# Shared-expert weight loads issued by ScalarE instead of SyncE

## What was changed

ScalarE (`act`) issues the loads for the coming steps right behind the high parts of `hs` in each shared step; SyncE (`sp`) keeps only the first three loads. The waits and the amount loaded are as before.

```diff
+        def load_sgu(eng, n):
+            if n:
+                eng.wait_ge(s("sgu_lo"), n)
+            eng.dma_start(sraw_gu[:], io["moe_sgu"][n % SH_CHUNKS]).then_inc(s("sraw_gu"), 16)
+
+        def load_sd(eng, n):
+            if n:
+                eng.wait_ge(s("sd_lo"), n)
+            eng.dma_start(sraw_d[:], io["moe_sd"][n % SH_CHUNKS]).then_inc(s("sraw_d"), 16)
...
         @block.sync
...
-            load_sgu(0)
-            load_sd(0)
+            load_sgu(sp, 0)
+            load_sd(sp, 0)
...
-            load_sgu(1)
+            load_sgu(sp, 1)
             for kind, n in items:
-                if kind == "S":
-                    if n + 2 < N_SH:
-                        load_sgu(n + 2)
-                    if n + 1 < N_SH:
-                        load_sd(n + 1)
-                elif kind == "R" and n == -1:
+                if kind == "R" and n == -1:
...
-                elif n > CMB:
+                elif kind == "F" and n > CMB:
                     store_x(n - 1)
...
         @block.scalar
...
                     hs_split(n)
+                    if n + 2 < N_SH:
+                        load_sgu(act, n + 2)
+                    if n + 1 < N_SH:
+                        load_sd(act, n + 1)
```

More of the change, by code:

```diff
@@ L2813, in _ @@
             tile_owner = {}
[L2815 to L2823, removed]
             def owner_of(i):
```

## The program it belongs to

```python
shared = jnp.einsum('ti,hi->th', jax.nn.silu(x @ sh_gate_w.T) * (x @ sh_up_w.T), sh_down_w)
logits = x @ router_weight.T
probs = jax.nn.softmax(logits.astype(jnp.float32), axis=-1)
top_v, top_i = jax.lax.top_k(probs, TOP_K)
top_v = top_v / top_v.sum(axis=-1, keepdims=True)
...
for e in range(E):
    gu = x @ gate_up_proj[e].T
    gate, up = (gu[:, :I_MOE], gu[:, I_MOE:])
    cur = jax.nn.silu(gate) * up @ down_proj[e].T
    out = out + cur * combine[:, e:e + 1]
out = out + jax.nn.sigmoid(x @ shared_gate_w.T) * shared
...
x = x + _layernorm(_L1_ffn_ref(_layernorm(x, axis=-1), ...), axis=-1)
```

## Baseline

| | |
|---|---|
| Median of the runs | 2107.44 us |
| The profiled execution's own time | 2104.56 us |
| Its span in the profile | 2102.8 us |
| TensorE busy | 1973.7 us, 94% of the span |
| VectorE busy | 1491.9 us, 71% |
| ScalarE busy | 1179.2 us, 56% |
| GpSimd busy | 755.9 us, 36% |
| Granted TensorE clock, mean | 0.982 |
| `sraw_gu` loads, all from SyncE's queue | 44 of 512 KB |
| `sraw_d` loads, all from SyncE's queue | 44 of 256 KB |

### One profiled run, no edit

The page is one execution under the profiler, slowest core; times in us unless marked ns, Lnnn a source line. Parts: engine busy times, 40 slices in busy tenths (PEclk is TensorE's granted clock), DMA queues, the critical chain, the costliest instruction groups (busy, mean ns, idle before and its releaser), DMA issues. The chain is left out here.

```text
span 2102.8 us, 33161 instructions
## 1 busy us (share of the span) xinstructions
PE 1973.7 (94%) x10142; PEld 1663.6 (79%) x10142; DVE 1491.9 (71%) x3538; ACT 1179.2 (56%) x2962; POOL 755.9 (36%) x1072
## 2 busy tenths in 40 slices
PE   7999999989999999999999999859999999999996
PEld 6677777778788888888888888648788889987775
DVE  7788655897677676677676678875377778774664
ACT  6752221676666666666666666533376777773332
POOL 3441000575545555555545556630600000001442
PEclk9999999999999999999999999979999999999998
DMA  7343010244000000000000000122799999984552
GB/s 258 127 139 124 26 35 26 91 137 144 21 12 20 10 21 10 20 10 0 30 0 20 30 1 21 66 80 81 261 332 323 316 329 314 321 285 153 170 191 100
DMA packets 82632, 244.82 MB, mean 116 GB/s; under 512 B 10800, under 2 KB 11440, under 8 KB 80592
## 3 DMA queue, kind: packets, MB, share of 16 engines
q1 hardware_dynamic: 77376, 226.46, 31.2%
q0 software_dynamic: 5120, 16.78, 2.3%
HBM read 207.81 MB, written 45.61 MB: 121 GB/s over the span
## 5 line engine op out<-in xcount | busy, mean ns | idle before, releaser
L952 POOL TENSOR_SCALAR att_pr<-att_pr,rec_ri 128x384 f32<-128x384 f32 (+2 forms) x256 | 137.3, 549 | 245.4 <-DVE rec_ri L1446 245.4
L282 PE MATMUL l_xp<-att_w_hi,xT_hi 128*128 128x512 f32 x512 | 206.1, 403 | 18.1 <-ACT att_qkv L1991 10.5
L282 PE MATMUL l_xp<-att_w_hi,xT_lo 128*128 128x512 f32 x512 | 203.9, 398 | 0.0
L282 PE MATMUL l_xp<-att_w_lo,xT_hi 128*128 128x512 f32 x512 | 203.9, 398 | 0.0
L2020 ACT ACTIVATE att_pr<-att_pr,rec_nb,rec_r 128x384 f32<-128x384 f32 (+2 forms) x256 | 168.0, 659 | 38.1 <-DVE rec_nb L1417 38.0
L1991 ACT ACTIVATE att_qkv<-l_xp 128x512 f32<-128x512 f32 x128 | 76.3, 596 | 189.2 <-PE l_xp L282 176.1
L2924 POOL DMA_INDIRECT y<-moe_rows,moe_slotA x16 | 16.0, 1000 | 412.4 <-DMA moe_rows<-moe_lo_f 409.3
L2013 ACT ACTIVATE att_pT_hi<-l_out 128x768 fp32r<-128x768 f32 (+2 forms) x128 | 93.7, 732 | 102.5 <-PE l_t L282 101.7
L956 POOL TENSOR_TENSOR att_rot<-att_rot,att_rot 128x384 f32<-128x384 f32 x128 | 129.4, 1011 | 21.3 <-DVE att_rot L1440 21.3
L282 PEld LDWEIGHTS l_xp<-att_w_hi,xT_hi 128*128 128x128 f32 x512 | 97.1, 190 | 47.5 <-POOL att_w_lo L924 10.4
L1401 DVE TENSOR_TENSOR att_q_lo<-l_xp,att_q_hi 128x256 fp32r<-128x256 f32 x128 | 54.0, 422 | 111.2 <-ACT att_k_hi L1998 111.2
(11 more groups left out here) (326 smaller groups left out, 6649.4 us busy)
## 6 DMA issues: line engine op xcount, KB each, us to landing
y<-in_moe_rt SPq DMA_DIRECT2D x59, 704.0 KB, 6.3
y<-in_moe_rt SPq DMA_DIRECT2D x39, 768.0 KB, 6.2
moe_sraw_gu<-in_moe_sgu SPq DMA_DIRECT2D x44, 512.0 KB
moe_sraw_d<-in_moe_sd SPq DMA_DIRECT2D x44, 256.0 KB
moe_xs<-in_zeros SPq DMA_DIRECT2D x39, 256.0 KB, 7.6
moe_lo_f<-moe_xs SPq DMA_DIRECT2D x39, 256.0 KB, 6.5
moe_rows<-moe_lo_f SPq DMA_DIRECT2D x39, 256.0 KB, 6.3
att_raw_w<-in_qkv_w SPq DMA_DIRECT2D x8, 1024.0 KB, 4.7
```

Source lines behind the costliest of these rows:

```text
L282: mm = pe.matmul(out, lhsT, rhs, start=(i == 0), stop=(i == len(terms) - 1))
L952: pool.tensor_scalar(p, p, ri[:, j % 2, g:g + 1], 1.0, ALU.mult, ALU.mult).then_inc(sa("p"), 1)
```

## Measured

The edit hardly moved the run time (-0.36%).

The changed kernel takes 2099.87 us (median of 12 runs) against 2107.64 us before (12 runs): ratio 0.9964, 95% interval 0.9953 to 0.9976, some 7.8 us less. The profiled execution took 2098.78 us with a span of 2097.0 us, 5.8 us under the span of before; mean granted TensorE clock 0.982 in both.

A forecast was written before the change was run, and what follows sets the result against it. The last stage was held bound by weight loads queued behind SyncE's store waiting for GpSimd. Some 8 us gained there, 10 x 0.4 less about 2 lost in first steps, 1 or 2 from clock: about 8 less, 2099 us, range 2089 to 2113.

The forecast's parts named there:

- The store's wait as the bound: Last stage: SyncE's store of finished rows waits for GpSimd, 92.3 us, and the weight loads queue behind it in order.
- the gain of the last stage: Last stage: a step falls from 9.38 to about 8.8 us, gaining 14 x 0.6, some 8 us.
- The total: Whole kernel: about 8 us less, 2099 us, range 2089 to 2113; chance of faster 0.62.
- that 8.8: Last stage: length of a shared step in us, with the load estimated to land in 4.5 us.
- a load landing 4.5 us after the high parts end: Last stage: estimated load time; one landing in 4.1 us would be free between high parts' end and split.
- the two it named: Loads on the chain of the kernel before, said to take 3.87 and 5.29 us.
- The first shared steps: First shared steps, bound by TensorE: the new loop may cost 10 x 0.4 us, about 2 us of it hidden.
- 2 us of slack: First shared steps: slack that gate products have, hiding about 2 us of the 10 x 0.4 us cost.
- The routed tiles: Routed steps, three to a shared one: loads have ample time, ScalarE's extra issues cost nothing on the path.
- Clock: Granted clock: fewer pauses may return 1 or 2 us.
- The other side, 2116 us: Late loads take 5.29 us everywhere: steps 9.5 us, last stage gains nothing, first steps lose 10 x 1.1 minus 2; slower 0.18.

## Review

### Why the prediction was right, and where it was not

In the last stage a shared step is counted from ScalarE's high parts of the hidden values `hs` to the next ones. In between ScalarE's split writes the high parts of the next raw weights and VectorE's split their low parts. Before and after the change a calm step takes 8.30 to 8.44 us, a slow one 9.8 us or more.

**Main cause.** Before the change, the weight load of the next shared step stood in SyncE's list behind the store of a finished row tile, which waits for GpSimd's addition, and behind the residual load. In five slow steps it was issued 1.3 to 2.0 us after ScalarE's high parts began. Moving only that store and residual load one tile later, with all weight loads left on SyncE, brought the kernel from 2105.8 to 2093.9 us, so these two transfers ahead of the load were the cost. With ScalarE issuing the loads in the last stage alone the kernel took 2098.4 us, in the first stages alone 2106.8 us. With ScalarE's loads held back only until GpSimd's addition had ended, as SyncE's store was, it took 2101.4 us: most of the gain stayed. With them held back until SyncE had issued store and residual load, it took 2105.4 us, against 2104.7 us of the kernel before in the same set of runs. So the gain is the earlier moment of issue in the last stage.

**The store's wait as the bound, and the gain of the last stage: right in size.** Forecast were 8.8 us a step and some 8 us of gain; over the 14 steps from the gate products of step 29 to those of step 43 the changed kernel took 122.81 us, 8.77 a step, against 131.26. The wait for GpSimd was only part of the delay: the two issues that follow it made the load late.

**The total: in part luck.** 2099.87 us came within a microsecond of the 2099 forecast, but a loss of 2 us forecast for the first steps did not come, and a gain of 1 or 2 us from the clock, which no run shows, was to offset it. Nor is the 0.03 us by which the step was missed a sign of precision, as a single trace of the stage scatters by some 3 us.

**How that 8.8 is made up: wrong.** The prediction let every step pay for a load landing 4.5 us after the high parts end. Its own figures, 8.33 us and 0.37 for the load that lands in 4.5 instead of 4.13, give 8.7 and not 8.8; and the chain of the kernel before holds five such loads, of 3.87 to 5.29 us, not the two it named. The load is issued as the high parts begin, 0.6 us earlier, so calm steps take 8.30 to 8.44 us and wait for nothing. The average comes from four slow steps of 9.8 to 10.8 us. One stands at the end of a block of tokens, where ScalarE also evicts four accumulators, 2.40 us in all; it takes 10.6 us or more in all eight kernels traced. In the other three the weights came 0.4 to 0.6 us too late for a calm step, and VectorE's split of the down weights then met GpSimd's addition and took 1.78 us, not 0.68.

**A term that was missing: VectorE against GpSimd.** The prediction put the lost time down to the late load alone. In one slow step of the kernel before, 0.93 us is the load and 1.55 us a split stretched from 1.22 to 2.77 us beside GpSimd's 128x512 addition; over the five slow steps with late weights it is 7.8 us of lateness and 4.5 us of stretch. With that addition cut to one column, and the loads still late, all splits took 1.2 to 1.3 us, the stretch from the gate products of step 26 to those of step 43 fell from 156.4 to 151.5 us in the traces, and the kernel took 2102.1 us against 2104.7. The addition also makes the price a step: before, weights split 0.8 to 2.4 us late all gave 10.7 to 10.8 us, as VectorE's split then ended 1.1 us after the addition; with the small addition steps of 8.7 to 10.7 us followed the lateness.

**The first shared steps: a mis-sized term.** The prediction charged them 10 x 0.4 us less 2 us of slack, for which it gave no row. From the gate products of step 0 to those of step 10 it was 82.81 us before and 82.85 after: zero. ScalarE does wait for the weights there, 29.9 us in nine waits against 4.6 us in three before, but TensorE does not pause.

**The routed tiles: right.** No cost was forecast. The two traces differ by 2.6 us there, but three kernels with the unchanged code in that stretch took 2.1 to 2.9 us more than the kernel before too.

**Clock: not shown.** The prediction added 1 or 2 us returned by the clock. The mean granted clock over the whole run is 0.982 in both kernels, in the last stage 0.97 before and 0.99 after. Before, three groups of twelve gate products, each behind a pause of 2.1 us, took 4.41 to 4.58 us instead of 2.80, at a granted clock of 0.63 to 0.64, so partly at 1.2 GHz (in the first group matmuls started 0.43 us apart and at last 0.23); after the change there was one, behind a pause of 2.0 us. No run separates what the difference is worth.

**The other side, 2116 us, did not come.** It asked for loads that take 5.29 us in every step. In three of the eleven steps that mix a tile the split did begin 5.2 to 5.4 us after the load's issue; in the others it began with the end of the norm of the mixed tile, or, at the block's end, behind the four evictions.

### What to carry to other kernels

In an in-order queue, ask of each transfer which waits stand ahead of it, and move a store that waits for a slow producer behind the loads that the critical engine needs; the queue that carries a load mattered less here than the moment at which it is issued. Add to the price of a late transfer what the late work then meets: here that was another engine's instruction, which made a load 0.8 us late as dear as one 2.4 us late. A wait that ends before some other work on the same engine does is free, so put back a wait by itself before calling it the cause.

### What the runs showed of the hardware

- **DMA issue on ScalarE.** An issue that follows an activation in the program, with its waits already met, starts with that activation, 2015.74 beside 2015.73 us, and not behind its 0.63 us.
- **Own queue.** Weights on ScalarE's queue (q10 in the profile), issued at SyncE's old moment, gained nothing that can be measured: 2105.4 against 2104.7 us. The Trainium skill, "DMA: Bandwidth & Descriptors", section "Issuing engines are not separate DMA queues", says that DMAs run on the same 16 DMA engines whichever engine starts them; this run fits that.
- **VectorE beside GpSimd.** A VectorE subtraction of 128x1024 with both inputs in SBUF took 1.22 us alone and up to 2.88 us beside GpSimd's 128x512 addition; in five steps of the kernel before it ended 1.1 us after the addition's end, whichever of the two began first in the profile. One of 128x512 took 0.68 us alone and 1.78 beside the addition in the changed kernel, and ended some 0.55 us after it. The Trainium skill, "SBUF — State Buffer", section "Who interferes with whom", says that a VectorE instruction with two SBUF inputs contends with a GpSimd instruction that reads SBUF, that the shared port pair is an exclusive lock, and that the order of issue decides who blocks. The fixed distance to the addition's end agrees with a lock; the order does not show in the profile's starts, as VectorE was ahead by 0.36 us in the step with 2.77 us and yet was the one stretched.
- **GpSimd's gather beside VectorE.** In the kernel before, GpSimd's second gather of a tile took 1.84 to 1.86 us when it began during VectorE's 128x1024 split, and 0.96 to 0.97 us in the slow steps, where the split came later. So in a slow step the addition comes some 0.8 us earlier in the step, just as the split comes later. No run separates why the gather is longer.
- **Scatter inside a run.** Stretches whose instructions are the same differ between kernels by some 3 us, so a difference of one pair of traces is not yet an effect.
